# Two graph-attention layers with expert layers: inverse spreads on ScalarE, row scaling on GpSimd, one exponential per score

**Profile.** One profiled execution on the slowest core, in us unless ns is written; L12 is line 12 of the kernel. 1 busy time (PEld: TensorE's weight loads), 2 busy tenths in 40 slices (PEclk: granted clock), 3 DMA queues, 4 the chain that ended last, 5 costly groups with the idle time before them and its releaser, 6 DMA issues.

```text
span 1246.8 us, 27039 instructions
## 1 busy us (share of the span) xinstructions
PE 991.0 (79%) x7093; PEld 863.5 (69%) x7093; DVE 722.1 (58%) x3197; ACT 690.9 (55%) x2248; POOL 739.7 (59%) x866
## 2 busy tenths in 40 slices
PE   5778888886139999999999579888888428987880
PEld 3566777775139999999999567777777316766660
DVE  4578898988515555555554259989888512222220
ACT  2688898995015555555555378878777103333330
POOL 2237378887734444444444315888787727777776
PEclk9899999997569999999999789999999556566665
DMA  8024332251446666666666201222221166666650
GB/s 190 13 83 133 103 121 65 68 127 40 109 127 183 186 187 185 186 186 184 186 182 176 60 15 53 68 65 74 62 66 36 54 146 162 164 166 167 165 144 9
DMA packets 173475, 146.41 MB, mean 117 GB/s; under 512 B 29010, under 2 KB 144572, under 8 KB 173328
## 3 DMA queue, kind: packets, MB, share of 16 engines
q1 hardware_dynamic: 151024, 108.66, 33.7%
q0 software_dynamic: 18272, 34.15, 8.1%
q10 hardware_dynamic: 4032, 1.89, 0.7%
HBM read 96.27 MB, written 52.17 MB: 119 GB/s over the span
## 4 chain that ended last, share of the span: by engine, by line
PE 39%; issue 15%; SPq 14%; DVE 12%; POOL 12%; ACT 5%; DMA 2%; POOLq 0%; ACTq 0%; DVEq 0%
PE bank L1114 12%; PE bank L1099 11%; POOL xs L433 8%; SPq L371 5%; SPq L368 5%; PE bank L990 3%; POOL rstd L415 2%; DVE pm L587 2%; PE bank L1010 2%; SPq L257 2%; DVE nmax L611 2%; PE bank L1019 2%; DVE stC L484 2%; PE bank L1111 1%; PE bank L1020 1%
## 5 line engine op out<-in xcount | busy, mean ns | idle before, releaser
L433 POOL DMA_INDIRECT xs<-stag,dst x256 | 262.1, 1024 | 85.7 <-issue 82.7
L925 ACT ACTIVATE hT<-bank,wt 128x128 f32<-128x128 f32 x620 | 177.4, 368 | 184.2 <-PE bank L1114 147.1
L454 POOL DMA_INDIRECT x2d<-ob,xi x155 | 152.3, 982 | 190.6 <-DVE ob L822 183.6
L461 POOL DMA_INDIRECT out<-oq,xq x160 | 162.1, 1013 | 71.2 <-issue 45.7
L1114 PE MATMUL bank<-w2s,hT 128*128 x1240 | 189.7, 289 | 0.0
L1114 PEld LDWEIGHTS bank<-w2s,hT 128*128 128x128 f32 x1240 | 163.3, 192 | 3.9
L1099 PE MATMUL bank<-xnT,wt 128*128 128x128 f32 x1240 | 165.4, 277 | 0.0
L1099 PEld LDWEIGHTS bank<-xnT,wt 128*128 128x128 f32 x1240 | 152.3, 193 | 0.1
L813 DVE COPY xnT<-bank 128x128 f32<-128x128 f32 x155 | 45.2, 292 | 151.8 <-PE bank L1091 148.5
L901 ACT ACTIVATE xs_<-xb,rstd 128x128 f32<-128x128 f32 x256 | 84.0, 430 | 65.3 <-issue 56.8
L934 ACT ACTIVATE xnqT<-bank 128x512 f32<-128x512 f32 x40 | 23.9, 597 | 172.0 <-PE bank L990 165.1
(11 more groups left out here) (202 smaller groups left out, 2181.0 us busy)
## 6 DMA issues: line engine op xcount, KB each, us to landing
wt<-wpd SPq DMA_DIRECT2D x155, 258.0 KB
vq<-vpd SPq DMA_DIRECT2D x160, 80.5 KB
xq<-xs SPq DMA_DIRECT2D x160, 66.0 KB, 1.9
xi<-xs SPq DMA_DIRECT2D x155, 66.0 KB
xb<-in_x SPq DMA_DIRECT2D x32, 256.0 KB, 2.9
xb<-x2d SPq DMA_DIRECT2D x32, 256.0 KB, 3.0
wpd<-w1c SPq DMA_DIRECT2D x56, 129.0 KB, 2.9
xs<-stag,dst POOLq DMA_INDIRECT x256, 2.4
```

What stands on the lines that cost most here:

```text
L433: pool.indirect_dma_start(out=xs[l], out_offset=bass.IndirectOffsetOnAxis(ap=dst[b % ND][:, c:c + 1], axis=0), in_=stag[s][:, q, :], in_of ...
L454: pool.indirect_dma_start(out=x2d, out_offset=bass.IndirectOffsetOnAxis(ap=xi[t % NXI][:, ID:ID + 1].bitcast(U32), axis=0), in_=ob[t % NO] ...
L461: pool.indirect_dma_start(out=orow, out_offset=bass.IndirectOffsetOnAxis(ap=xq[j % NXQ][:, q, ID:ID + 1].bitcast(U32), axis=0), in_=oq[j % ...
L925: last = act.activation(hT[t % 2][:, j, :], HID[t % 2][:, j, :], ACT.Gelu, bias=wt[t % NW][:, c:c + 1])
```

**Timings so far.**

| what | value |
|---|---|
| median of 3 runs | 1241.52 us (1239.15 to 1243.67) |
| profiled execution, time and span | 1248.65 us, 1246.8 us |
| busy PE / DVE / ACT / POOL, share of the span | 79% / 58% / 55% / 59% |
| the same, 60 to 385 us (mostly graph layer 0) | 237 / 247 / 229 / 207 us of 325 |
| the same, 690 to 1000 us (mostly graph layer 1) | 241 / 232 / 209 / 206 us of 310 |
| average step of layer 0 (chain of waits: weights at 156.74 and, 14 steps on, at 270.42) | 8.12 us |
| average step of layer 1 (first and last xT at 709.12 and 952.4, 31 steps) | 7.85 us |
| L901 scaling of a group on ScalarE, four activations | 1.28 us |
| L415 power on GpSimd, x74 | 112.9 us, mean 1526 ns |
| L990 turn of four blocks, TensorE (step at 204.94) | 0.64 us |
| L1058 ranks in layer 0, every fourth step | 1.65 us in the chain of waits |
| L1046 logits, TensorE, in the step at 204.03 | 1.06 us |

**Computes.**

```python
def layernorm(x):                      # (x - mean) / sqrt(var + 1e-5)
    ...
def gnn(x, adj, W, a, alpha, act):     # alpha 0.2 and elu in layer 0, 0.01 and relu in layer 1
    h = x @ W
    e = leaky_relu((h @ a1)[:, :, None] + (h @ a2)[:, None, :], alpha)
    att = softmax(where(adj > 0, e, -big), axis=-1)
    return act(att @ h)
x = x + gnn(layernorm(x), adj, W_0, a_0, 0.2, elu)
x = x + top2_of_8_experts(layernorm(x))      # gelu, weights softmax(two best logits)
x = x + gnn(layernorm(x), adj, W_1, a_1, 0.01, relu)
x = x + best_of_32_experts(layernorm(x))     # relu
```

**Modification.** The power on GpSimd becomes, on ScalarE, a logarithm and exp(-log/2), for the entering rows (A) and the rows after the graph layer (C). GpSimd scales the entering rows with one operation of 128x512. ScalarE copies the scores to SBUF (sc); VectorE forms the leaky maximum lr = max(slope * s, s) from the scores and that copy, and the row maximum of lr; ScalarE takes one exponential of lr with row sums, in place of two exponentials whose maximum VectorE took with row sums. The sigmoid of the routing weights is built from an exponential in place of Tanh, with four small VectorE operations per batch. VectorE takes inverse sums ahead of the scores.

```diff
 GpSimd
-                pool.tensor_tensor(ve[:, c], mv...[:, c, 1], eps[:, l, c], ALU.add)
-                pool.tensor_tensor(rstd[e % 2][:, c], ve[:, c], neghalf[:, c], ALU.pow)
-                    pool.tensor_copy(stag[s][:, :, RS], rstd[e % 2][:, G:])
+            def scaled(n):
+                pool.wait_ge(sem(f"x_in{n % NX}"), 16 * (n // NX + 1))
+                after(pool, "rstdA", n)
+                after(pool, "tx_ps", n - 1)
+                pool.tensor_tensor(xs_[:, :, :], xb[n % NX][:, :, :], rstd[n % 2][:, :].unsqueeze(2).broadcast_to([P, G, P]),
+                                   ALU.mult).then_inc(sem("xn_g"), 1)
...
                     if i in leave:
                         scatter(l * NG + leave[i], 0)
+                    if i < NG:
+                        scaled(l * NG + i)
+                    if i in leave:
                         scatter(l * NG + leave[i], 1)
 VectorE
-                for q in range(G):
-                    last = dve.scalar_tensor_tensor(pm[:, q, :], p1[:, q, :], 0.0, p2[:, q, :], ALU.max, ALU.max,
-                                                    accum_out=rsum[:, q:q + 1])
...
-                after(dve, "s_ps", n)
+                after(dve, "s_copy", n)
                 after(dve, "exps", n - 1)
-                link(dve.reduce_max(nmax[:, :], g4(SB[n % 2]), AX.X, negate=True))
-                dve.scalar_tensor_tensor(nm[:, :], nmax[:, :], SLOPE[l], nmax[:, :], ALU.mult, ALU.min).then_inc(sem("nm"), 1)
+                link(dve.scalar_tensor_tensor(lr[:, :, :], g4(SB[n % 2]), SLOPE[n // NG], sc[:, :, :], ALU.mult, ALU.max))
+                dve.reduce_max(nm[:, :], lr[:, :, :], AX.X, negate=True).then_inc(sem("nm"), 1)
 ScalarE
+            act.preload_act_table_set("natural_log_exp_and_others")
...
-                        act.activation(th[:, 0:ORDER[b][1] * G], hd[:, 0:ORDER[b][1] * G], ACT.Tanh).then_inc(sem("th"), 1)
+                        act.activation(eg[:, 0:ORDER[b][1] * G], hd[:, 0:ORDER[b][1] * G], ACT.Exp).then_inc(sem("eg"), 1)
                     if 0 <= i - 2 < NG:
                         after(act, "nm", m)
-                        after(act, "pm", m - 1)
+                        after(act, "pt_ps", m - 1)
+                        after(act, "rinv", m - 1)
                         for q in range(G):
-                            act.activation(p1[:, q, :], S[:, q, :], ACT.Exp, bias=nm[:, q:q + 1])
-                            last = act.activation(p2[:, q, :], S[:, q, :], ACT.Exp, bias=nm[:, q:q + 1], scale=SLOPE[l])
+                            last = act.activation(pw[:, q, :], lr[:, q, :], ACT.Exp, bias=nm[:, q:q + 1], accum_out=rsum[:, q:q + 1])
+                    if i < NG:
+                        after(act, "momentsA", n)
+                        act.activation(lv[:, 0, :], mv[:, 0, :, 1], ACT.Ln, bias=eps[:, 0:1]).then_inc(sem("logA"), 1)
+                    if 0 <= i - 5 < NG:
+                        after(act, "momentsC", n - 5)
+                        act.activation(lv[:, 1, :], mv[:, 1, :, 1], ACT.Ln, bias=eps[:, 1 - l:2 - l]).then_inc(sem("logC"), 1)
+                    if i < NG:
+                        after(act, "logA", n)
+                        after(act, "xn_g", n - 2)
+                        act.activation(rstd[n % 2][:, :], lv[:, 0, :], ACT.Exp, scale=-0.5).then_inc(sem("rstdA"), 1)
+                    if 0 <= i - 5 < NG:
+                        after(act, "logC", n - 5)
+                        act.activation(stag[(n - 5) % NS][:, :, RS], lv[:, 1, :], ACT.Exp, scale=-0.5).then_inc(sem("rstdC"), 1)
+                    if 0 <= i - 1 < NG:
+                        after(act, "s_ps", n - 1)
+                        after(act, "nm", n - 2)
+                        act.activation(sc[:, :, :], g4(SB[(n - 1) % 2]), ACT.Copy).then_inc(sem("s_copy"), 1)
                     if 0 <= i - 4 < NG:
...
-                    if i < NG:
-                        for q in range(G):
-                            last = act.activation(xs_[:, q, :], xb[n % NX][:, q, :], ACT.Copy, scale=rstd[...][:, q:q + 1])
-                        last.then_inc(sem("xn_g"), 1)
 TensorE
-                        after(pe, "exps", m - 2)
+                        after(pe, "nm", m - 2)
...
-                        after(pe, "pm", n - 2)
+                        after(pe, "exps", n - 2)
-                        turn(XP, pm, "pt_ps")
+                        turn(XP, pw, "pt_ps")
```

More of the change, by code:

```diff
@@ L106, in program @@
         cmat = sb("cmat", [P, P])
-        eps = sb("eps", [P, 2, 2 * G])
-        neghalf = sb("neghalf", [P, 2 * G])
+        eps = sb("eps", [P, 2])
         mask = [sb(f"mask{l}", [P, P], BF16) for l in range(2)]
@@ L150, in program @@
         mv = sb("mv", [P, 2, G, 2])
-        ve = sb("ve", [P, 2 * G])
-        rstd = [sb(f"rstd{s}", [P, 2 * G]) for s in range(2)]
+        lv = sb("lv", [P, 2, G])
+        rstd = [sb(f"rstd{s}", [P, G]) for s in range(2)]
         hg = [sb(f"hg{s}", [P, T]) for s in range(3)]
-        nmax = sb("nmax", [P, G])
         nm = sb("nm", [P, G])
-        p1 = sb("p1", [P, G, P])
-        p2 = sb("p2", [P, G, P])
-        pm = sb("pm", [P, G, P])
+        sc = sb("sc", [P, G, P])
+        lr = sb("lr", [P, G, P])
+        pw = sb("pw", [P, G, P])
         pt = sb("pt", [P, T])
@@ L175, in program @@
         hd = sb("hd", [P, RB])
-        th = sb("th", [P, RB])
+        eg = sb("eg", [P, RB])
+        ga = sb("ga", [P, RB])
+        gb = sb("gb", [P, RB])
         ka = sb("ka", [P, RB])
@@ L382, in _ @@
                                pattern=[[-1, P]], channel_multiplier=1).then_inc(sem("ident"), 1)
[L383 to L386, removed]
+            pool.memset(eps[:, 0:1], EPS)
+            pool.memset(eps[:, 1:2], EPS * EPS / (1.0 + EPS))
             pool.iota(revi[:, :], pattern=[[-1, E1]], base=E1, channel_multiplier=0)
@@ L398, in _, with identities @@
             pool.memset(pad[:, ID:ID + 1].bitcast(I32), NOWHERE).then_inc(sem("pad"), 1)
[L400 to L404, removed]
-                if i < NG:
[L406 to L424, removed]
+            def scaled(n):
[4 more added lines that the diff above has]
+                                   ALU.mult).then_inc(sem("xn_g"), 1)
+            def identities(n):
+                if n >= NS:
+                    pool.wait_ge(sem(f"scattered{n % NS}"), 16 * G * (n // NS))
+                pool.iota(stag[n % NS][:, :, ID].bitcast(I32), pattern=[[P, G]], base=T * (n % NG),
+                          channel_multiplier=1).then_inc(sem("ids"), 1)
             def scatter(n, half):
@@ L430, in scatter @@
                 after(pool, "ids", n)
+                after(pool, "rstdC", n)
                 for q in (2 * half, 2 * half + 1):
@@ L444, in graph_layer @@
                 for i in range(max(leave) + 1):
-                    if i < NG + 5:
-                        spreads(l, i)
+                    if 5 <= i < NG + 5:
+                        identities(l * NG + i - 5)
                     if i in leave:
                         scatter(l * NG + leave[i], 0)
+                    if i < NG:
+                        scaled(l * NG + i)
+                    if i in leave:
                         scatter(l * NG + leave[i], 1)
@@ L478, in stats @@
                 l, g = divmod(n, NG)
[L479 to L482, removed]
+                after(dve, f"log{k}", n - 1)
                 for q in range(G):
@@ L579, in expert_weights, with inverse_sums @@
                     dve.tensor_copy(w1c[:, :, H0:EW], AB[1][:, P:P + E0 * 2].rearrange("p (e c) -> p e c", e=E0)).then_inc(sem("w1c"), 1)
-            def weights(n):
+            def inverse_sums(n):
                 after(dve, "exps", n)
-                after(dve, "pt_ps", n - 1)
                 after(dve, "er", n - 3)
-                for q in range(G):
-                    last = dve.scalar_tensor_tensor(pm[:, q, :], p1[:, q, :], 0.0, p2[:, q, :], ALU.max, ALU.max,
-                                                    accum_out=rsum[:, q:q + 1])
-                last.then_inc(sem("pm"), 1)
-                after(dve, "pm", n)
                 dve.reciprocal(rinv[n % 3][:, :], rsum[:, :]).then_inc(sem("rinv"), 1)
@@ L606, in scores @@
             def scores(n):
-                l = n // NG
-                after(dve, "s_ps", n)
+                after(dve, "s_copy", n)
                 after(dve, "exps", n - 1)
-                link(dve.reduce_max(nmax[:, :], g4(SB[n % 2]), AX.X, negate=True))
-                dve.scalar_tensor_tensor(nm[:, :], nmax[:, :], SLOPE[l], nmax[:, :], ALU.mult, ALU.min).then_inc(sem("nm"), 1)
+                link(dve.scalar_tensor_tensor(lr[:, :, :], g4(SB[n % 2]), SLOPE[n // NG], sc[:, :, :], ALU.mult, ALU.max))
+                dve.reduce_max(nm[:, :], lr[:, :, :], AX.X, negate=True).then_inc(sem("nm"), 1)
             def ge3(t, k, E):
@@ L654, in pair0 @@
                 w = k * G
-                dve.tensor_tensor(ka[:, 0:w], k1[:, 0:w], k2[:, 0:w], ALU.max)
```

(43 more changed lines are left out.)

**Outcome.** New time over old: 1.0713, so slower.

The changed kernel takes 1330.05 us (median of ten runs, 1323.84 to 1336.39) against 1241.55 us in the same runs: ratio 1.0713, 95% interval 1.0685 to 1.0741, 88.5 us slower. The forecast was 1308 us, 1266 to 1352. The profiled execution of the changed kernel (1323.39 us, span 1321.6) lies just under the lowest of these runs, that of the kernel before (1248.65 us, span 1246.8) just over the highest, so the traces differ by 74.8 us, less than the medians.

A forecast was written before the change was run, and what follows sets the result against it. The prediction took a loop through ScalarE and TensorE in the two graph layers as the bound: +53 us in layer 0, +29 in layer 1, -16 in the tails, sum +66, so 1308 us, 1266 to 1352 in eight cases of ten.

The forecast's parts named there:

- a loop: Graph layers: ScalarE-TensorE loop, lengthened by sc's wait for same-step scores; layer 0 9.4 us, 9.8 with ranks, against 8.1.
- the relieved engines could not help: Graph layers: VectorE and GpSimd, relieved of work by the change, cannot shorten the loop between ScalarE and TensorE.
- Layer 0: First graph layer: the longer loop of 9.4 us, 9.8 with ranks, adds 53 us over 31 steps.
- the lower clock of TensorE: Graph layers: a larger share of steps at TensorE's lower clock would add to the +66 us; no size given.
- Layer 1: Second graph layer: loop of 8.4 us, 8.8 with ranks, against 7.85, adds 29 us over 31 steps.
- The tails behind the layers: GpSimd work behind each layer: loses five powers and companions, about 8 us each, 16 us in both.
- The counter-case: GpSimd's power and ScalarE's total set the pace, copy's wait hidden: about 1195 us; faster by over 0.3% had 0.12.

**Why the prediction was right, and which term was too small.**

The main cause of the 88.5 us is one place in ScalarE's order: the copy of the scores, put between the exponentials and the outputs, makes ScalarE wait for scores that TensorE computes in the same step, inside the loop that sets the step. Put alone into the kernel before, that copy took it from 1240.9 to 1352.1 us; moved behind the outputs in the changed kernel, with all else kept, it gave back 70 us (1330.05 to 1260.2).

- The prediction drew a loop: xT (the next group, transposed), the scores, the copy, the outputs, x1T (the transposed sum), the logits, two transposes on TensorE, next xT. This holds. At full clock it gave 9.4 us for a step of layer 0 without ranks (the counting products of every fourth step); the three of sixteen steps of the changed kernel that ran wholly at full clock took 9.09 to 9.10 us, where the kernel before has steps of 7.45. With ranks it gave 9.8 on average; the changed kernel with TensorE's idle time filled, whose clock averaged 0.97, took 9.85. That the relieved engines could not help holds too: GpSimd's busy time fell from 739.7 to 653.0 us and ScalarE's from 690.9 to 660.9, while the time rose.
- Layer 0 was put at 53 us more and took 69 more (269.1 to 338.5 us). The term too small is the lower clock of TensorE, which the prediction named as an addition without a number. The wait leaves TensorE idle for some 2.35 us in each step; soon behind it the feature products took up to 2.0 us in place of 1.14, and the granted clock averaged 0.85 over sixteen steps (0.97 in the kernel before). With that gap filled by products made three times, a step fell from 10.87 to 9.85 us, layer 0 from 338.5 to 312.2 and the kernel from 1330 to 1295.5.
- Layer 1 was put at 29 us more and took 20 more (243.2 to 263.5). Its steady step rose by 0.93 us (7.96 to 8.89, over the last 25 steps), and 0.95 was forecast; that is luck in part. The ten of these steps that ran at full clock took 8.37 us on average, where the loop was put at 8.8, and the fifteen with a granted clock of 0.83 to 0.91 took 9.24: the loop was put too long by about what the clock, left without a number, took. The first six steps, in which the loop is not yet full, took 41.2 us in place of 44.2.
- The tails behind the layers were to gain 16 us, for the powers that GpSimd no longer takes there; from the last xT of layer 0 to the first of layer 1 it took 9.9 us less, and from the last of layer 1 to the end 4.3 less. The parts, 69 and 20 more and 14 less, make up the 74.8 us by which the traces differ; the medians differ by 14 us more, which no row here places.
- The counter-case, the wait hidden behind exponentials and logarithms and about 1195 us, fell: ScalarE was ready 2.0 us ahead of the scores in layer 0 and 1.1 in layer 1.

The Trainium skill, "PSUM — Partial Sum Buffer", section "Engine vs sequencer instructions", says that ScalarE's queue is strict FIFO. The trace agrees: for 2.01 us nothing of ScalarE ran ahead of the waiting copy, though the outputs behind it read a buffer finished one step before.

What stays open is the rest: with the copy behind the outputs the kernel was still 1.0129 times the kernel before (interval 1.0086 to 1.0172). In its trace the copy's half microsecond is still in the loop, the logarithm waits up to 0.78 us for VectorE's moments, five groups of VectorE's operations that meet GpSimd's scaling take 30.0 us over sixteen steps of layer 0 in place of 17.6, TensorE still idles for up to 1.87 us ahead of the logits, and the clock is 0.91; which share each has was not tried. Nor do the logarithms, the single exponential and GpSimd's scaling have a price of their own here. With the copy made by VectorE in place of ScalarE the kernel took 1261.0 us; VectorE, busy for 141.85 of 150.75 us there, is most likely the limit, which no run tested.

**What to carry to other kernels.**

In a software pipeline with a fixed order per engine, ask of every operation that is moved or added which step's data it waits for: one short operation on same-step data, ahead of work that was ready, can put another engine's latency into the loop (2.0 us of waiting in a step of 10.3 here), however idle the engines are on average. Put it behind the ready work, and follow the loop through all engines to see who is next. Where the new wait leaves TensorE idle, price the loop with its matmuls at the lower clock as well, from rows of the trace that show them at that level.

**What the runs showed of the hardware.**

Filling TensorE's idle time with useless products made a kernel 34.5 us faster: granted clock 0.97 in place of 0.85 in layer 0.

A GpSimd multiply of 128x512 (1.05 us) holds up most of the VectorE operations with two inputs in SBUF that it meets. In the kernel with the copy on VectorE, a product of 128x128 that takes 0.29 us elsewhere took 1.65 and ended 0.15 us behind GpSimd's end:

```profile
205.84 1.65 DVE L617 TENSOR_TENSOR lk<-la,rev 128x128 f32<-128x128 f32 x1
...
206.29 1.05 POOL L402 TENSOR_TENSOR xs_<-xb,rstd 128x512 f32<-128x512 f32 x1
```

An operation with one input was not held up: in the changed kernel a maximum over the same 128x128 kept its 0.29 us.

```profile
198.86 0.29 DVE L617 TENSOR_REDUCE k<-lk 128x16 f32<-128x128 f32 x1
...
198.92 1.04 POOL L402 TENSOR_TENSOR xs_<-xb,rstd 128x512 f32<-128x512 f32 x1 [3.94 <-ACT stag L881]
```

The Trainium skill, "SBUF — State Buffer", section "SBUF: two separate sides", says that VectorE and GpSimd share one pair of SBUF ports as an exclusive lock, which a VectorE operation with two SBUF inputs needs against a GpSimd operation that reads SBUF, so that the one that comes second blocks fully. The trace agrees as to the block. On who wins it leaves a doubt: by the recorded starts the VectorE operation came 0.45 us earlier and still ended last, but GpSimd's spans are rough, so this is not settled.

On ScalarE an exponential with row sums brings an accumulator read of 0.19 us and starts 0.39 us after the one before it, where plain exponentials start 0.25 us apart: four with sums take 1.55 us, eight plain ones took 2.0.
